# A transformer block on eight cores: another order of loads, engine work and down projections, scales and biases spread by matmuls, and an unbroken run of dummy matmuls

## The edit

- **Loads.** The repeated loads of scales and biases and the load of an identity are gone. One row of scales and 36 rows of biases come in over ScalarE's queue, behind a read of 16 x 16 weights that nothing uses; matmuls with ones spread them over the partitions, the biases as the first matmul of the projections. GpSimd makes the identity. Block 0's gate and up come right behind x; the weights of the projections, side by side in memory now, behind block 3's.
- **Start.** x comes in two transfers. The layernorm's small steps run once for both tiles; ScalarE normalizes tile 0 and VectorE tile 1, each in two halves of the columns, and the transposes go by halves. Fourteen dummy matmuls stand before them, 10 and 4 with the spreading of the scales between, where there were ten.
- **TensorE.** Down projections of block n-2 follow gate and up of block n from n = 2 to the end, with their waits one by one; the last two are done piece by piece of the output. Queries, keys and values are one set of 384-column matmuls behind block 3.
- **Engines.** ScalarE and VectorE finish the hidden values of a block one block later, and the weights are prepared in another order. Weights are scaled by matrix up to block 3.

```diff
-WARM_UP = 10
+WARM_UP, WARM_UP_MORE = 10, 4
-    GU_RING, DN_RING, H_RING, DOWN_LAG = 4, 4, 3, 2
+    QKV = 3 * DH
+    GU_RING, DN_RING, H_RING = 4, 4, 4
...
+    BY_MATRIX = 4
...
+    STEADY = 4
+    SCALE_AT = {n: [n + 3] for n in range(4, NBLK - 3)}
+    SPLIT_AT = {n: [n + 2] for n in range(4, NBLK - 2)}
+    DN_AT = {n: [n - 1] for n in range(4, NBLK - 3)} | {NBLK - 3: [NBLK - 4, NBLK - 3], NBLK - 2: [NBLK - 2, LAST]}
     DN_SCALED_BY_ACT = range(2, NBLK)
-    SCALE_AT = {0: [3], 1: [4, 5]} | {n: [n + 4] for n in range(2, NBLK - 4)}
-    SPLIT_AT = {1: [3, 4]} | {n: [n + 3] for n in range(2, NBLK - 3)}
-    DN_SCALE_AT = {1: [2], 2: [3], 3: [4], 4: [5, 6]} | {n: [n + 2] for n in range(5, NBLK - 2)}
-    DN_SPLIT_AT = {n: [n] for n in range(5)} | {5: [5, 6]} | {n: [n + 1] for n in range(6, NBLK - 1)}
-    EXP_STEP = 7
...
-            for m, w in enumerate((wk, wv)):
-                sp.dma_start(wkv[:, m], w.rearrange("(kb p) d h -> p kb (d h)", p=P)).then_inc(wkv_in[m], 16)
-            sp.dma_start(ident[:], identity).then_inc(ident_in, 16)
-            sp.dma_start(scale[:], scales.rearrange("(o n) s -> o n s", o=1).broadcast_to([P, NBLK, SCALES])
-                         ).then_inc(scale_in, 16)
-            load_gate_up(0)
+                sp.dma_start(acc[:, t], x_tiles[t]).then_inc(x_in[t], 16)
+            sp.dma_start(w_raw[:, 0, GATE], w_all[0, :, GATE]).then_inc(gu_in[0], 16)
+            sp.dma_start(w_raw[:, 0, UP], w_all[0, :, UP]).then_inc(up0_in, 16)
             load_gate_up(1)
-            sp.dma_start(wq_raw[:], wq.rearrange("(kb p) d h -> p kb (d h)", p=P)).then_inc(wq_in, 16)
             load_gate_up(2)
             load_down(0)
-            sp.dma_start(bq_raw[:], bq.rearrange("(o d) h -> o (d h)", o=1).broadcast_to([P, D * H])
-                         ).then_inc(bias_in, 16)
-            sp.dma_start(bkv[:, 0:DH], bk.rearrange("(o d) h -> o (d h)", o=1).broadcast_to([P, DH])
-                         ).then_inc(bias_in, 16)
-            sp.dma_start(bkv[:, DH:], bv.rearrange("(o d) h -> o (d h)", o=1).broadcast_to([P, DH])
-                         ).then_inc(bias_in, 16)
             load_gate_up(3)
             load_down(1)
+            sp.dma_start(wkv[:], wkv_all).then_inc(wkv_in, 16)
+            sp.dma_start(wq_raw[:], wq).then_inc(wq_in, 16)
             for n in range(4, NBLK):
                 load_gate_up(n)
...
+            def transpose_half(half):
+                for t in (1, 0):
+                    if t:
+                        pe.wait_ge(xn_dve_done, half + 1)
+                    else:
+                        pe.wait_ge(xn_act_done, half + 1)
+                    for i in range(KB // 2):
+                        kb = KB_HALVES[half].start + i
+                        last = pe.transpose(x_turned[half][:, i, t * P:(t + 1) * P], xn[:, t, kb * P:(kb + 1) * P], ident[:])
                 last.then_inc(t_done, 1)
...
+            def spread_scales():
+                pe.wait_ge(scales_in, 16)
+                pe.wait_ge(ones_set, 1)
+                pe.matmul(ps_scale[:, 0:NBLK * SCALES], ones[:], scale_row[:], start=True, stop=True
+                          ).then_inc(scale_spread, 1)
...
+            def spread_biases(t):
+                pe.matmul(keys_values_queries_of(t), ones_r[:], bias_parts[:], start=True, stop=False)
+            def keys_values_queries(t):
                 cols = slice(t * P, (t + 1) * P)
-                parts = [(kb, a, w) for a, w in ((xT_hi, wkv_hi), (xT_lo, wkv_hi), (xT_hi, wkv_lo)) for kb in range(KB)]
-                pe.wait_ge(xhi_done, t + 1)
-                pe.wait_ge(wkv_hi_done, 2)
+                to = keys_values_queries_of(t)
...
+            def first_gate_up():
+                for w, xt, m, first, final in ((gu_hi, xT_hi, GATE, True, False), (gu_hi, xT_hi, UP, True, False),
+                                               (gu_lo, xT_hi, GATE, False, False), (gu_hi, xT_lo, GATE, False, True),
+                                               (gu_hi, xT_lo, UP, False, False), (gu_lo, xT_hi, UP, False, True)):
+                    ps_m, done = (ps_g, g_done) if m == GATE else (ps_u, u_done)
+                    if first and m == GATE:
+                        pe.wait_ge(gate0_hi_done, 1)
+                    elif first:
+                        pe.wait_ge(bias_lo_done, 1)
+                        spread_biases(0)
+                        pe.wait_ge(gu_hi_done, hi_count(0, UP))
+                    if w is gu_lo:
+                        pe.wait_ge(gu_lo_done, gu_count(0, m))
+                    if xt is xT_lo and m == GATE:
+                        pe.wait_ge(xlo_done, 2)
+                    for kb in range(KB):
+                        if first and m == GATE:
+                            pe.wait_ge(xhi_done, kb // (KB // 2) + 1)
+                        last = pe.matmul(ps_m[:, 0, 0:T], w[:, 0, m, kb * P:(kb + 1) * P], xt[:, kb, :],
+                                         start=first and kb == 0, stop=final and kb == KB - 1)
+                    if final:
+                        last.then_inc(done, 1)
...
-                if n == 0:
-                    pe.wait_ge(q_moved, 1)
-                pe.wait_ge(dn_lo_done, n + 1)
...
+            def down_tile(n, t, to, cols=slice(0, E), first=False, final=False):
+                for i, (h, w) in enumerate(down_parts(n)):
+                    if i == 1:
+                        pe.wait_ge(hlo_done, n + 1)
+                    if i == 2:
+                        pe.wait_ge(dn_lo_done, n + 1)
+                    last = pe.matmul(to, h[:, t * P:(t + 1) * P], w[:, cols], start=first and i == 0,
+                                     stop=final and i == 2)
+                return last
+            def wait_down(n):
+                pe.wait_ge(dn_hi_done, n + 1)
+                pe.wait_ge(hhi_done, n + 1)
+            def down(n):
+                wait_down(n)
+                for t in range(TILES):
+                    last = down_tile(n, t, ps_y[:, t], first=n == 0, final=n == LAST - 2 and t == 1)
+                last.then_inc(y_done, 1)
...
+            def last_downs():
+                wait_down(LAST - 1)
+                pe.wait_ge(att_ops, VALUES_READ)
+                pe.wait_ge(gu_scaled, gu_count(LAST, UP))
+                for t, cols, to in OUT_PIECES:
+                    down_tile(LAST - 1, t, to, cols, first=t == 1)
+                    if t == 0:
+                        wait_down(LAST)
+                    down_tile(LAST, t, to, cols, final=True).then_inc(tile_done, 1)
             pe.wait_ge(warm_up_set, 1)
-            for i in range(WARM_UP):
-                pe.matmul(ps_g[:, 0, :], warm_up[:, 0:P], warm_up[:], start=True, stop=True)
-            pe.wait_ge(ident_in, 16)
-            for t in range(TILES):
-                transpose_tile(t)
-            for t in range(TILES):
-                keys_values(t)
-            for n in range(NBLK):
+            warm(WARM_UP)
+            spread_scales()
+            warm(WARM_UP_MORE)
+            pe.wait_ge(ident_set, 1)
+            for half in range(2):
+                transpose_half(half)
+            first_gate_up()
+            for n in range(1, NBLK):
                 gate_up(n)
-                if n == 1:
-                    for t in range(TILES):
-                        queries(t)
-                if DOWN_LAG <= n < LAST:
-                    down(n - DOWN_LAG)
-            for n in range(LAST - DOWN_LAG, NBLK):
-                down(n)
+                for earlier in DOWN_AT.get(n, []):
+                    down(earlier)
+                if n == 3:
+                    keys_values_queries(0)
+                    pe.wait_ge(silu_done, n + 1)
+                    spread_biases(1)
+                    keys_values_queries(1)
+                if n == 4:
+                    pe.wait_ge(kv_moved, 1)
+            last_downs()
...
+            def centre():
+                act.wait_ge(ln_ops, LN_STEPS.index("less_mean0") + 1)
+                nc.scalar.activation(xn[:, 0], acc[:, 0], ACT.Identity, bias=less_mean[:]).then_inc(centred, 1)
+            def normalize():
+                act.wait_ge(centred, 1)
+                act.wait_ge(ln_ops, LN_STEPS.index("rstd") + 1)
+                for cols in COL_HALVES:
+                    nc.scalar.mul(xn[:, 0, cols], xn[:, 0, cols], rstd[:, 0:1]).then_inc(xn_act_done, 1)
...
...
+            act.dma_start(touched[:], w_all[0, 0:16, GATE, 0:16]).then_inc(touched_in, 16)
+            act.dma_start(bias_raw[:], biases).then_inc(bias_in, 16)
...
-            act.wait_ge(scale_in, 16)
-            nc.scalar.copy(scale_ps, scale[:]).then_inc(scale_copied, 1)
-            for t in range(TILES):
-                x_hi(t)
-            for n in range(2):
-                for m in (GATE, UP):
-                    matrix_hi(n, m)
+            centre()
+            square_roots()
+            copy_scales()
+            normalize()
+            x_hi(0)
+            x_hi(1)
```

(246 more changed lines are left out.)

205 lines of the change are left out of this document (88 added, 117 removed).

## The program it belongs to

```python
xn = (x - mean(x)) / sqrt(var(x) + 1e-5)            # x: 2048 rows of 512
# attention inside each row: 16 positions d, e; 8 key heads, each shared by 4 query heads
q = einsum('bse,edh->bsdh', xn, Wq) + bq            # Wq: 512 x 16 x 32
k = repeat(einsum('bse,edh->bsdh', xn, Wk) + bk, 4, axis=-1)   # Wk: 512 x 16 x 8
v = repeat(einsum('bse,edh->bsdh', xn, Wv) + bv, 4, axis=-1)
attn = softmax(einsum('bsdh,bseh->bsde', q, k) / sqrt(16))
att = einsum('bsde,bseh->bsdh', attn, v)
# gated feed-forward, w1 and w3: 1792 x 512, w2: 512 x 1792, one scale for each 128 x 128 block
h = silu(xn @ (w1 * s1).T) * (xn @ (w3 * s3).T)
out = x + att + h @ (w2 * s2).T
```

## The kernel as it stood

| what | value |
|---|---|
| time before, 3 runs | 91.68 us (91.36 to 91.90) |
| span of the profiled execution, slowest core (3) | 90.0 us |
| spans of the eight cores | 83.4 to 90.0 us |
| mean granted TensorE clock of core 3, of all cores | 0.924, 0.924 to 1.000 of full |
| TensorE busy | 75.4 us (84%) |
| VectorE, ScalarE, GpSimd busy | 64.4, 54.4, 55.4 us |
| read from memory by one core | 13.65 MB |

### One profiled run, no edit

The page is one execution under the profiler, slowest core; times in us unless marked ns, Lnnn a source line. Parts: engine busy times, 40 slices in busy tenths (PEclk is TensorE's granted clock), DMA queues, the critical chain, the costliest instruction groups (busy, mean ns, idle before and its releaser), DMA issues.

```text
span 90.0 us, 1408 instructions; the slowest of 8 cores (83.4 to 90.0 us)
## 1 busy us (share of the span) xinstructions
PE 75.4 (84%) x489; PEld 67.9 (75%) x489; DVE 64.4 (72%) x87; ACT 54.4 (60%) x123; POOL 55.4 (62%) x39
## 2 busy tenths in 40 slices
PE   4951299999990079999999999999999999999950
PEld 1301099999980078999999989898989899999840
DVE  0428969498000496999999999997399989882860
ACT  6015427937200097994396999999999967832100
POOL 3003706956900049999969589999779999650000
PEclk9999555999999555999999999999999999999999
DMA  1996899999889999999999970000000000000006
GB/s 40 118 288 128 261 329 332 299 138 20 21 61 241 330 354 332 349 347 340 356 335 358 403 295 14 0 0 7 0 0 0 0 0 0 0 7 0 0 16 217
DMA packets 7350, 14.26 MB, mean 158 GB/s; under 512 B 688, under 2 KB 2992, under 8 KB 7344
## 3 DMA queue, kind: packets, MB, share of 16 engines
q1 hardware_dynamic: 7344, 14.18, 57.3%
HBM read 13.65 MB, written 0.52 MB: 158 GB/s over the span
## 4 chain that ended last, share of the span: by engine, by line
PE 61%; DMA 22%; SPq 10%; DVE 2%; issue 1%; DVEq 0%
DMA w_raw<-w_all 22%; PE ps_u L261 21%; PE ps_y L276 21%; PE ps_g L261 18%; SPq L180 3%; SPq L187 2%; PE ps_y L282 2%; SPq L183 1%; SPq L189 1%; DVE w_raw L489 1%; SPq L202 1%; SPq L198 1%; SPq L200 1%; DVE acc L639 1%; SPq L190 1%
## 5 line engine op out<-in xcount | busy, mean ns | idle before, releaser
L406 POOL TENSOR_TENSOR gu_lo<-w_raw,gu_hi 128x1024 fp32r<-128x1024 f32 x11 | 26.4, 2408 | 11.2 <-ACT gu_hi L326 11.2
L489 DVE TENSOR_TENSOR w_raw<-w_raw,ps_scale 128x1024 f32<-128x1024 f32 x11 | 13.4, 1215 | 9.1 <-DMA w_raw<-w_all 9.1
L411 POOL TENSOR_TENSOR dn_lo<-w_raw,dn_hi 128x512 fp32r<-128x512 f32 x14 | 18.7, 1343 | 1.4 <-ACT dn_hi L344 1.4
L326 ACT CAST gu_hi<-w_raw 128x1024 fp32r<-128x1024 f32 x11 | 11.5, 1043 | 9.2 <-DVE w_raw L489 9.2
L333 ACT ACTIVATE w_raw<-w_raw,scale 128x128 f32<-128x128 f32 x48 | 15.3, 395 | 0.0
L261 PE MATMUL ps_u<-xT_hi,gu_hi 128*128 128x256 f32 x56 | 9.6, 295 | 5.2 <-DVE h_lo L509 5.2
L261 PEld LDWEIGHTS ps_u<-xT_hi,gu_hi 128*128 128x128 f32 x56 | 8.1, 201 | 5.4 <-DVE h_lo L509 5.4
L423 POOL TENSOR_TENSOR gu_lo<-w_raw,gu_hi 128x512 fp32r<-128x512 f32 x6 | 7.7, 1314 | 5.2 <-ACT gu_hi L319 5.2
L276 PE MATMUL ps_y<-dn_hi,h_hi 128*128 128x512 f32 x26 | 10.7, 411 | 0.0
L276 PE MATMUL ps_y<-dn_lo,h_hi 128*128 128x512 f32 x26 | 10.5, 403 | 0.0
L276 PE MATMUL ps_y<-dn_hi,h_lo 128*128 128x512 f32 x26 | 10.4, 398 | 0.0
(11 more groups left out here) (76 smaller groups left out, 134.5 us busy)
## 6 DMA issues: line engine op xcount, KB each, us to landing
w_raw<-w_all SPq DMA_DIRECT2D x14, 512.0 KB, 14.8
w_raw<-w_all SPq DMA_DIRECT2D x14, 256.0 KB, 14.2
wq_raw<-wq SPq DMA_DIRECT2D x1, 1024.0 KB, 11.6
acc<-x SPq DMA_DIRECT2D x4, 128.0 KB, 3.5
wkv<-wk SPq DMA_DIRECT2D x1, 256.0 KB, 5.0
wkv<-wv SPq DMA_DIRECT2D x1, 256.0 KB, 5.5
bq_raw<-bq SPq DMA_DIRECT2D x1, 256.0 KB, 13.0
out<-acc SPq DMA_DIRECT2D x1, 256.0 KB, 2.1
```

The costliest lines, as they stand in the source:

```text
L326: nc.scalar.copy(gu_hi[:, n % GU_RING], w_raw[:, n, GATE:UP + 1]).then_inc(gu_hi_done, 1)
L406: nc.gpsimd.tensor_tensor(gu_lo[:, n % GU_RING], w_raw[:, n, GATE:UP + 1], gu_hi[:, n % GU_RING].bitcast(F32), ALU.subtract).then_inc(gu_l ...
L411: nc.gpsimd.tensor_tensor(dn_lo[:, n % DN_RING], w_raw[:, n, DOWN], dn_hi[:, n % DN_RING].bitcast(F32), ALU.subtract).then_inc(dn_lo_done, 1)
L489: nc.vector.tensor_tensor(w, w, scale_operand(scale_ps[:, n], 0, 2 * KB), ALU.mult).then_inc(gu_scaled, 1)
```

## Timing with the edit

The kernel now needs 10.9% less time.

The changed kernel takes 81.82 us (median of 5 runs, 81.79 to 82.47) against 91.88 us before (5 runs, 91.36 to 93.09). The ratio is 0.8908, 95% interval 0.8856 to 0.896. The forecast was 80.7 us.

The account below looks back on a forecast made before the run. TensorE was taken as the bound: start 9.8 us, fourteen blocks 59.6, projections 4.6, early waits 1.8, stretch after TensorE's end 3.2, and 1.7 from span to median give 80.7 us, range 77.5 to 85.0.

Parts of the forecast that it names:

- The slow DMA stretch: From 20 to 25 us DMA engines are 90% busy at 25 GB/s, against 266 later; blamed on repeated biases ahead of block 3's weights.
- The rival: The slow stretch belongs to the weights and moves to the projections behind block 3: 92.5 us; no chance of its own given.
- the idle stretch and the half clock behind it: TensorE's DMA wait until 30.41 us, then twelve matmuls in 2.93 us instead of 1.43; removing the biases gives both back.
- The start: With x alone ahead in the queue and small steps done once, the first real gate matmul comes at 9.8 us.
- The sum: Start, fourteen blocks at 4.26 us, projections and early waits put TensorE's end at 75.8 us and the span at 79.0 us.
- The joined projections: Queries, keys and values as 26 matmuls of 384 columns, about 0.18 us each, 4.6 us.
- The allowance of 1.8 us: Added to TensorE's time for early waits on GpSimd's low parts and a short spell of half clock.
- The stretch behind TensorE's end: From TensorE's end to the span's end, 3.2 us before the change, expected to stay.
- VectorE as the nearby limit: About 62 us of work in a span 11 us shorter; if VectorE falls behind in attention, TensorE waits some 2 us.

## Looking back

### Why the prediction was right, and which of its terms were off

**The slow DMA stretch belonged to the repeated biases: right, and the main cause.** The kernel before read each bias row 128 times ahead of block 3's weights, and on the slowest core the DMA engines were 90% busy at 25 GB/s; the change reads one small table and spreads it by matmuls. With the same bytes read from 128 copies the rate there was 299 GB/s and TensorE no longer stopped. Without the bias loads, and with nothing else changed, the kernel before took 0.9413 of its time (0.9285 to 0.9542), 5.4 us less. With biases and scales both read from copies it took 0.9343 (0.9242 to 0.9445): 6.0 of the 10 us. Putting only the three repeated bias loads back into the changed kernel, read by nobody, cost 5.6 us and brought back the gap and the half clock behind it (twelve matmuls in 2.93 us instead of 1.44). The rival, that the weights themselves were slow and the stretch would move behind block 3, falls: the changed kernel moves 352 GB/s from 20 to 25 us. All runs used eight cores, so they do not show whether the row is slow because one core reads it 128 times or because eight cores read it at once.

**"Removing the biases gives back the idle stretch and the half clock behind it": right.** With the bias loads taken out TensorE needed 62.6 us from block 0's first gate matmul to its end on six of the eight cores and 63.0 on a seventh (the eighth was held up by one VectorE addition that took 6.79 us); before it had needed 62.9 to 70.0 us, 70.0 on the slowest core. Copies of the biases alone shortened this stretch as much (to 62.6 to 63.3 us on seven cores), but the whole time fell by only 2.5 us, since two cores got their scales at 15 us and began block 0 at 21 us. Late scales are not a cost that the kernel before had: it read them in the same repeated way and had them at 9.9 to 12.0 us, and reading them from copies too brought them no earlier (9.3 to 13.1 us). Why they were late in that one run stays open.

**The start: right to a microsecond, with a reason missing.** The forecast put the first real gate matmul at 9.8 us; it came between 8.5 and 10.8 us, at 10.79 us on the slowest core. That the kernel before ran its key and value projections largely at half speed (four matmuls in 1.05 us instead of 0.64) was not named as a cost to be saved, and four more dummy matmuls turned out to be the second cause. Without them the changed kernel took 0.9215 of the time before instead of 0.8908, 2.8 us more (about 1 to 5 by the intervals), and the first four gate matmuls took 1.53 to 1.56 us on six cores instead of 0.90. Even fourteen were too few for the slowest core of the changed kernel, and its row of the clock hides it by reading 1.00:

```profile
7.25 1.91 PE L207 MATMUL ps_g<-warm_up 128*128 128x512 bf16 x4
8.96 1.06 PE L217 MATMUL ps_y<-ident,xn 128*128 128x128 f32 x4
```

The other seven took 1.03 to 1.16 us for these dummies and 0.60 to 0.63 us for the first four transposes. On the slowest core they stand in the chain with no idle between them.

**The sum, on the slowest core.** TensorE ended at 77.71 us against 75.8 forecast. The start is 1.0 us of that. The joined projections took 5.1 us (4.76 from 26.21 to 30.97, and 0.37 for the bias matmul of the first tile) against 4.6. The allowance of 1.8 us for early waits on GpSimd and a spell of half clock was 2.1 us in all and otherwise made up: 0.8 us in block 0 (10.79 to 14.80 for 3.2 us of matmuls), where the chain goes through ScalarE's rounding of x (0.60 us at 10.71) and not through GpSimd, and 1.3 us after 49 us that the forecast did not have. That the total nearly fits is luck. The stretch behind TensorE's end was 2.6 us, not 3.2. The span of the profiled run was 80.3 us and the slowest core of the other four runs 79.6 to 79.7 us, against 79.0. These runs took 2.1 to 2.2 us more than their slowest span, where 1.7 was assumed.

**VectorE as the nearby limit: wrong.** It was named as the engine to fall behind, with about 62 us of work (it has 64.4 us before and 64.3 after). It was busy 23.99 of the 25 us from 35 to 60 us, and TensorE did not wait for it there. ScalarE became the limit: it finishes hidden values one block later and has two blocks of lead for the weights instead of three. The kernel before has the same two table loads in its loop (1.28 us each) and no wait behind them. In the changed kernel they pass on to GpSimd and to TensorE. With the exponential replaced by a function that needs no other table, 0.9 of the 1.3 us of late waits went, and as much on every core. The Trainium skill, "ScalarE: Activation LUTs", section "What ACT_TABLE_LOAD costs", gives about 1283 ns for the load; the trace's 1.28 us agrees. It adds a drain of 1380 ns; here the load began 0.01 us after the instruction ahead of it ended (50.16 us) and the exponential 0.02 us behind the load, so the cost counted here is the 1.28 us alone.

**What the parts do not show.** Repeated reads (6.0 us) and the four dummies (2.8 us) leave about 1.2 of the 10 us, within the intervals, if the two add up; no run shows that they do. The order of down projections and engines was not tried alone; its late waits cost 1.3 us, so nothing here shows that it gains anything.

### What to carry to other kernels

A small row that many partitions need should be read once and spread on the chip, or stand in memory as copies: 384 KB of repeated reads take longer (5.1 us, an estimate from the 77 GB/s measured on one core) than 1 MB of weights (3.0 us, from 352 GB/s), and a page of the profile shows it as DMA engines that are busy at a small part of their rate. Look at every core's chain before sizing what a removed wait is worth, for the next-slowest core may wait for something else, and compare each stretch with the same one before: what looks like a cost in a run may have come with that run. Where an engine loses lead, count its rare long operations, such as table loads, against what lead is left.

### What the runs showed of the hardware

- **A clock row can read 1.00 while matmuls run at half speed.** In the run with ten dummies core 1's mean clock was 0.996 and its row for 12.5 to 15 us reads

```profile
12.50:15.00 2.50, 2.50 (x12) 2.50 (x12) 1.71 (x3) 1.65 (x4) 1.75 (x3) 1.00 1.06 347
```

  but its groups of four 256-column matmuls took 1.05 us, as on core 3 of the kernel before at a granted clock of 0.50, and 0.64 us only from 17.5 us. The slowest core of the changed kernel shows the same: 1.00, and four transposes in 1.06 us where other cores take 0.63. The Trainium skill, "TensorE: Matmul & The Clock Gate", section "Seeing it yourself", warns that the clock's trace events were "observed to be unreliable"; this run agrees. The durations decide.
- **The length of a gap does not decide whether the speed falls.** In the changed kernel three cores idled 1.40, 1.63 and 1.88 us before the transposes, and four transposes took 0.63 us, full speed. With ten dummies one core idled only 1.20 us there, behind matmuls at full speed, and its transposes took 1.01 us. What ran ahead of the gap differed by the four dummy matmuls.
- **Ten dummies do not always raise the speed.** They took 3.64 to 4.45 us on the eight cores of that run. On two of the cores with 4.45 us the next two matmuls still took 0.93 us instead of 0.55, and block 0 began at half speed though one of these cores had idled only 0.33 us before its transposes. A slow start is thus not proof that a gap lowered the clock; look at the durations ahead of the gap.
